# Leaving out 21 idle matmuls: 14 ahead of the first layer and 7 behind the last

## The chip, the cores and the metric

The kernel runs on one NeuronCore of a Trainium2 chip. The metric is the device time of one execution in microseconds (us), median over several executions. The engines are called by short names: PE is TensorE (PEld its weight loads), DVE is VectorE, ACT is ScalarE, POOL is GpSimd, SP is SyncE, which here only issues DMAs.

## The reference, cut to what matters

Four layers run one after the other on x, four sequences of 256 rows by 256 features, all in float32. Layers 0, 2 and 3 are adapters: each sequence picks one of three experts.

```python
h = gelu(x @ W_down[role] + b_down[role])        # 256 -> 128
y = x + h @ W_up[role] + b_up[role]              # 128 -> 256
x = layernorm(y) * gamma[role] + beta[role]
```

Layer 1 is an attention block with two perceptrons of hidden width 1024:

```python
attn_out = softmax((x @ Wq) @ (x @ Wk).T / 16) @ (x @ Wv) @ Wp + bp
cms_out  = gelu(attn_out @ cW1 + cb1) @ cW2 + cb2 + one_hot(code)
modifier = gelu(concat(attn_out, cms_out) @ mW1 + mb1) @ mW2 + mb2
x = clip(x + cms_out + modifier, 0, 1)
```

## The kernel before, in words

Features lie on the 128 partitions, in two halves. The program is one list of steps, `SCHEDULE` (lines 52 to 67), and every engine goes through the same list and takes from it what is its own. Between engines there are only semaphores. Steps are named by kind, then layer and sequence: `D.00` is the down projection of layer 0 for sequence 0 (PE at line 1173, its gelu on ACT at line 768), `U.00` the up projection with the residual added by transposes (lines 1224 and 1229), `RB.00` adds the up bias to the residual, `BC.0` turns the landed rows of biases (line 1155), `N` and `T` are the layer norm and the transposes back (lines 963 and 1256). `MN`, `Y`, `V`, `S`, `E`, `PT` and `A` are the attention; `H1`, `CMS`, `H2A`, `H2B` and `MOD` the perceptrons, which are the bulk of the work between 36 and 168 us. `F` and `G` are the layer norm of the last layer, whose rows go out by DMA (line 683). `x`, `adp`, `mn` and `w` load inputs, adapters and weights.

Most products on PE are made of three passes in a float32 form of reduced precision (fp32r), with each operand split in a high and a low part by ACT, DVE or POOL. Some steps (`D.00`, `D.01`, `D.02`, `D.23`, `D.31`, `D.33` and their `U`) run in plain float32 instead; the trace shows each such matmul as two.

The step `WARM.n` (lines 1144 to 1150) is n matmuls of 128x512 from the buffer `hidden` into a free PSUM bank of the ring. Nothing reads what they write. The first of them waits for POOL, which sets `hidden[:, 0]` to zero (line 692). There are three such steps: `WARM.13` and `WARM.1` in front of `BC.0`, and `WARM.7` at the end of the list, behind the last product of the kernel; there `hidden` holds used values. A PSUM bank of the ring is given to each step by a count over the list (lines 216 to 225), so that leaving steps out may give later ones another bank number.

Of the kernel before, what the change touches and what calls it, by code (L numbers as in the profile page):

```python
# [14 lines left out]
B, S, V = 4, 256, 256  # L15
# [3 lines left out]
E = 3  # L19
# [30 lines left out]


SCHEDULE = """
mn.0 WARM.13 WARM.1 BC.0 mn.1 RB.00 D.00 adp.00 adp.01 RB.01 x.1 BC.1 U.00 D.01 N.00 mn.3 mn.2 U.01 MN.0 T.00
BC.2 N.01 adp.02 MN.1 D.02 RB.02 Y.0 x.2 T.01 U.02 w.6 x.0 adp.03 x.3 S.0 RB.03 N.02 Y.1 w.0 w.10 w.8 E.0 w.7
V.0 S.1 T.02 BC.3 V.1 PT.0 E.1 Y.2 A.0 PT.1 S.2 w.1 A.1 D.03 V.2 adp.21 w.4 H1.00 w.2 H1.01 H1.02 H1.03 adp.20
CB.0 CMS.00 H2A.00 E.2 CMS.01 H1.04 w.3 CMS.02 w.5 U.03 CMS.03 w.11 H1.05 w.9 H1.06 PT.2 CMS.04 N.03 w.16
CMS.05 w.12 H1.07 T.03 CMS.06 CE.0 H2A.01 CMS.07 A.2 H2A.04 w.15 adp.22 H2B.00 H2B.01 w.14 w.18 Y.3 H2A.03 S.3
w.17 H2A.02 MOD.00 E.3 w.13 V.3 H2B.02 H2B.03 H2B.04 MOD.01 PT.3 H2A.06 H2A.05 A.3 MOD.02 adp.30 w.19 H2B.05
H2B.06 H2A.07 MOD.03 H2B.07 Z.01 MOD.04 Z.11 MOD.05 Z.00 MOD.06 H1.10 ZC.0 MOD.07 Z.10 H1.11 H1.12 H1.13 RB.20
CMS.10 CMS.11 D.20 ZC.1 H1.14 H2A.12 U.20 H1.15 RB.21 CMS.12 D.21 CMS.13 H1.16 N.20 adp.31 H1.17 CMS.14 CMS.15  # L60
U.21 T.20 CMS.16 H2A.14 CMS.17 N.21 RB.30 H2A.11 CE.1 H2A.10 H2A.20 H2A.13 H2B.10 adp.33 adp.32 H2B.11 H2B.12
H2B.13 H2A.21 H2A.15 RB.22 T.21 MOD.10 H2B.14 MOD.11 MOD.12 H2A.22 RB.31 H2A.17 RB.32 H2A.16 H2B.15 H2B.16
H2B.17 Z.20 H2B.20 H2A.23 MOD.13 MOD.14 Z.21 H2B.21 MOD.15 MOD.16 ZC.2 MOD.17 H2A.24 H2A.25 H2B.22 H2A.27 D.22
H2B.23 MOD.20 MOD.21 U.22 N.22 H2B.24 D.30 MOD.22 MOD.23 H2B.25 T.22 H2A.26 U.30 RB.23 H2B.26 MOD.24 H2B.27
D.32 F.30 MOD.25 Z.30 Z.31 END.0 END.1 adp.23 U.32 D.23 U.23 F.32 G.30 D.31 N.23 U.31 T.23 F.31 RB.33 G.32
D.33 G.31 U.33 F.33 G.33 WARM.7
"""
PLAIN = ("x", "mn", "w", "BC", "MN", "Y", "S", "E", "V", "PT", "A", "CB", "CE", "END", "WARM", "ZC")

# [1376 lines left out]
```

## Time and profile before

| | |
|---|---|
| median of 3 runs | 187.55 us (187.2 to 187.57) |
| the profiled execution | 187.1 us, its span 185.3 us |
| mean granted clock of PE over the span | 0.997 of full speed |
| busy share of the span | PE 96%, PEld 85%, DVE 55%, ACT 54%, POOL 28% |

The span runs from the first to the last instruction. The page cuts it into 40 slices of 4.6 us; in these two lines of it each digit is a slice, for PE the busy tenths, for PEclk the granted clock in tenths:

```profile
PE   5899999999999999999999999999999999999972
PEclk9999999999999999999999999999999999999998
```

PE's only slices below 8 are the first and the last two.

### The profile page before, as it was taken

What the parts mean: (1) busy time and instruction counts of PE and PEld (TensorE: products, weight loads), DVE (VectorE), ACT (ScalarE), POOL (GpSimd) and SP (SyncE); (2) the same over time, 40 slices, a digit from 0 to 9 for tenths busy, and PEclk for the clock granted to TensorE, in tenths of its full rate; (3) what the DMA queues carried; (4) which work ended last, traced back from release to release, by engine and by line L of the source; (5) the groups of instructions that cost most, each with busy time, mean ns of one, the idle gap of its engine ahead of it and who ended that gap; (6) DMA issues with size and microseconds to landing.
All of it is one profiled execution on the core that took longest, in us unless ns stands there. A gap on an engine that the chain in (4) does not pass through costs nothing.

```text
span 185.3 us, 3099 instructions
## 1 busy us (share of the span) xinstructions
PE 177.8 (96%) x1085; PEld 157.1 (85%) x1085; DVE 102.3 (55%) x255; ACT 99.3 (54%) x200; POOL 51.7 (28%) x67
## 2 busy tenths in 40 slices
PE   5899999999999999999999999999999999999972
PEld 4679999998888888888888889888999999999651
DVE  1249779855666476445212377344751035656794
ACT  3156979497947667375134265336347164375240
POOL 2221075978403898000020000301020002103541
PEclk9999999999999999999999999999999999999998
DMA  5599321257306279200000000000000000000033
GB/s 170 132 302 346 100 79 76 78 154 176 107 8 214 65 158 283 74 0 0 0 0 0 0 4 0 2 0 0 7 0 4 0 0 4 0 0 0 4 111 115
DMA packets 7823, 12.84 MB, mean 69 GB/s; under 512 B 1136, under 2 KB 2176, under 8 KB 7808
## 3 DMA queue, kind: packets, MB, share of 16 engines
q1 hardware_dynamic: 7664, 12.38, 22.2%
q10 hardware_dynamic: 144, 0.26, 0.4%
q8 instruction: 9, 0.15, 0.4%
q14 instruction: 6, 0.05, 0.1%
HBM read 11.59 MB, written 1.05 MB: 68 GB/s over the span
## 4 chain that ended last, share of the span: by engine, by line
PE 87%; DVE 5%; SPq 3%; issue 1%; DMA 1%; ACT 1%; DVEq 0%; ACTq 0%
PE ring L1134 52%; PE acc L1362 12%; PE acc L1385 11%; PE ring L1224 2%; PE ring L1173 2%; PE ring L1229 2%; SPq L657 2%; PE ring L1256 2%; PE ring L1239 2%; DVE res L1099 1%; DVE bn L943 1%; DMA gb<-in_expert_rows 1%; DVE res L1118 1%; PE acc L1347 1%; PE ring L1243 1%
## 5 line engine op out<-in xcount | busy, mean ns | idle before, releaser
L1134 PE MATMUL ring<-attn,w 128*128 128x512 f32 (+1 forms) x240 | 48.4, 348 | 0.0
L746 ACT ACTIVATE hidden<-ring,sv 128x512 fp32r<-128x512 f32 (+1 forms) x40 | 24.2, 606 | 44.8 <-PE ring L1134 24.6
L1026 DVE TENSOR_TENSOR hidden<-ring,hidden 128x512 fp32r<-128x512 f32 (+1 forms) x40 | 23.2, 583 | 43.5 <-ACT ring L747 43.4
L1134 PEld LDWEIGHTS ring<-attn,w 128*128 128x128 f32 x240 | 38.9, 189 | 5.5
L706 POOL TENSOR_TENSOR w<-raw,w 128x512 fp32r<-128x512 f32 x17 | 21.8, 1285 | 28.7 <-DVE w L908 24.6
L720 POOL TENSOR_TENSOR rstd<-veps,mhalf 128x2 f32<-128x2 f32 x12 | 8.3, 692 | 71.2 <-DVE veps L949 71.1
L1134 PE MATMUL ring<-cms,w 128*128 128x256 f32 (+1 forms) x144 | 24.8, 319 | 0.0
L1362 PE MATMUL acc<-hidden,w 128*128 128x512 f32 x96 | 24.4, 394 | 0.0
L1385 PE MATMUL acc<-hidden,w 128*128 128x256 f32 (+1 forms) x132 | 23.3, 322 | 0.0
L747 ACT ACTIVATE ring<-ring,sv 128x512 f32<-128x512 f32 (+1 forms) x40 | 22.9, 573 | 0.0
L1134 PEld LDWEIGHTS ring<-cms,w 128*128 128x128 f32 x144 | 21.1, 190 | 2.0 <-DVE cms L1037 0.2
L1385 PEld LDWEIGHTS acc<-hidden,w 128*128 128x128 f32 x132 | 19.6, 190 | 1.8
L1362 PEld LDWEIGHTS acc<-hidden,w 128*128 128x128 f32 x96 | 17.5, 188 | 3.5 <-issue 0.2
L943 DVE BATCH_NORM_STATS2 bn<-ring 128x6 f32<-128x256 f32 x24 | 9.3, 423 | 3.4 <-PE ring L1229 2.0
L1149 PE MATMUL ring<-hidden 128*128 128x512 f32 x21 | 7.6, 526 | 2.0 <-POOL hidden L692 2.0
L963 DVE TENSOR_SCALAR yn<-ring,mv,rstd 128x256 f32<-128x256 f32 x16 | 7.9, 539 | 1.7 <-POOL rstd L720 1.7
L1149 PEld LDWEIGHTS ring<-hidden 128*128 128x128 f32 x21 | 5.4, 265 | 3.3 <-POOL hidden L692 2.0
L712 POOL TENSOR_SCALAR res<-res,bcol 128x256 f32<-128x256 f32 x6 | 2.8, 477 | 19.1 <-DVE xin L1087 17.2
L1134 PE MATMUL ring<-xmid,mn 128*128 128x256 f32 x54 | 7.7, 289 | 0.0
L768 ACT ACTIVATE act_f<-ring,raw 128x256 f32<-128x256 f32 x6 | 2.8, 470 | 9.1 <-PE ring L1173 9.1
L1134 PEld LDWEIGHTS ring<-xmid,mn 128*128 128x128 f32 x54 | 7.0, 190 | 0.2
L702 POOL TENSOR_SCALAR w<-raw 128x512 fp32r<-128x512 f32 x11 | 6.9, 634 | 0.0
(124 smaller groups left out, 257.6 us busy)
## 6 DMA issues: line engine op xcount, KB each, us to landing
raw<-in_weights SPq DMA_DIRECT2D x24, 256.0 KB, 2.9
raw<-in_adapters SPq DMA_DIRECT2D x8, 256.0 KB, 3.5
raw<-in_adapters SPq DMA_DIRECT2D x4, 261.5 KB, 3.7
gb<-in_expert_rows SPq DMA_DIRECT2D x4, 256.0 KB, 6.1
out_x<-res SPq DMA_DIRECT2D x8, 128.0 KB, 1.8
res<-in_xs SPq DMA_DIRECT2D x3, 256.0 KB, 4.1
res<-in_xs ACTq DMA_DIRECT2D x1, 256.0 KB, 3.4
gb<-in_expert_rows SPq DMA_DIRECT2D x4, 4.0 KB
```

What stands on the lines that cost most here:

```text
L702: pool.tensor_scalar(split_target(i, HI), source(i), 1.0, 0.0, ALU.mult, ALU.add)\
L706: pool.tensor_tensor(split_target(i, LO), source(i), split_target(i, HI).bitcast(F32), ALU.subtract).then_inc(lo_sem["P"], 1)
L720: pool.tensor_tensor(rstd[:, n, i[1], :], veps[:, n, i[1], :], mhalf[:, :], ALU.pow)\
L746: a.activation(hi, src, ACT.Gelu, bias=bias).then_inc(done, 1)
L747: a.activation(whole, src, ACT.Gelu, bias=bias).then_inc(done, 1)
L943: v.bn_stats(bn[:, b, tt, :], up(i, tt)).then_inc(dve_link, 1)
L963: v.tensor_scalar(yn[:, k % 2, tt, :], up(i, tt), mv[:, n, b, tt, 0:1], rstd[:, n, b, tt:tt + 1], ALU.subtract, ALU.mult).then_inc(dve["N_ ...
L1026: v.tensor_tensor(hidden[:, m % HID_SLOTS, LO, 0:w], ring[bank_of[("H1" if phase == 0 else "H2A", i, 0)]][:, 0:w], hidden[:, m % HID_SLOTS ...
L1134: ins = t.matmul(out, l, r, start=(start and n == 0), stop=(stop and n == len(todo) - 1))
L1149: t.matmul(ring[bank_of[(kind, i, 0)]][:, :], hidden[:, 0, HI, 0:P], hidden[:, 0, HI, :], start=True, stop=True)
L1362: ins = t.matmul(acc[:, ft, cols(CHUNKS[c])], w2[:, p, ht, ft * P:(ft + 1) * P], hidden[:, m % HID_SLOTS, q, 0:w], start=(ht == 0 and n == 0),
L1385: ins = t.matmul(sums(g, ft), w4[:, p, ht, ft * P:(ft + 1) * P], hidden[:, m % HID_SLOTS, q, 0:w], start=(first and not (one_bank(g) and ft)),
```

## The change

Three words are taken out of the list of steps. The rest of the list keeps its order (it is only wrapped anew), and no other line changes.

```diff
 SCHEDULE = """
-mn.0 WARM.13 WARM.1 BC.0 mn.1 RB.00 D.00 adp.00 adp.01 RB.01 x.1 BC.1 U.00 D.01 N.00 mn.3 mn.2 U.01 MN.0 T.00
+mn.0 BC.0 mn.1 RB.00 D.00 adp.00 adp.01 RB.01 x.1 BC.1 U.00 D.01 N.00 mn.3 mn.2 U.01 MN.0 T.00 BC.2 N.01
...
-D.33 G.31 U.33 F.33 G.33 WARM.7
+D.33 G.31 U.33 F.33 G.33
```

The order of PE's instructions shows it at two places. At the start of the program before (ring is PSUM, gb the landed rows of biases, raw the landed weights, res the landed input), with the semaphores that each waits for:

```order
0 L1122 UNCONDITIONAL_BRANCH [waits barrier_Pool_Activation_PE_DVE_SP_release]
1 L1149 MATMUL ring<-hidden 128x512 [waits pool_zeros]
2 L1149 MATMUL ring<-hidden 128x512 x13
3 L1155 MATMUL ring<-ident,gb 128x4 [waits rows_landed0,pool_identity]
4 L1155 MATMUL ring<-ident,gb 128x4
5 L1173 MATMUL ring<-res,raw 128x256 [waits x_landed0,raw_landed2]
6 L1173 MATMUL ring<-res,raw 128x256 [waits x_landed0]
7 L1155 MATMUL ring<-ident,gb 128x4 [waits rows_landed1,pool_identity]
```

The same place now:

```order
0 L1122 UNCONDITIONAL_BRANCH [waits barrier_Pool_Activation_PE_DVE_SP_release]
1 L1155 MATMUL ring<-ident,gb 128x4 [waits rows_landed0,pool_identity]
2 L1155 MATMUL ring<-ident,gb 128x4
3 L1173 MATMUL ring<-res,raw 128x256 [waits x_landed0,raw_landed2]
4 L1173 MATMUL ring<-res,raw 128x256 [waits x_landed0]
5 L1155 MATMUL ring<-ident,gb 128x4 [waits rows_landed1,pool_identity]
```

The 14 matmuls on `hidden` are gone, and with them PE's wait for POOL's zeros; every instruction behind them keeps its place and its waits. At the end of PE's program, as the difference of the two (- is before):

```order
 L1229 MATMUL ring<-raw,act_f 128x256 [waits act_D]
 L1229 MATMUL ring<-raw,act_f 128x256
-L1149 MATMUL ring<-hidden 128x512 [waits act_T_hi]
-L1149 MATMUL ring<-hidden 128x512 x6
 L289 UNCONDITIONAL_BRANCH
```

Seven matmuls behind the last product are gone. The orders of DVE, ACT, POOL and SP are the same in both programs.

## Rows read from the trace of the kernel before

**Rows 1.** The page: busy us (share of the span) and instructions of each engine.
```profile
PE 177.8 (96%) x1085; PEld 157.1 (85%) x1085; DVE 102.3 (55%) x255; ACT 99.3 (54%) x200; POOL 51.7 (28%) x67
```
**Rows 2.** Busy time by stretch: length, busy us of engines, PEclk, DMA share, GB/s.
```profile
2.00:4.00 2.00, 2.00 (x5) 1.61 (x6) 0.00 (x0) 0.65 (x2) 0.06 (x1) 1.00 0.96 340
...
8.30:13.50 5.20, 5.06 (x28) 4.08 (x28) 2.45 (x11) 2.45 (x5) 0.75 (x2) 1.00 0.98 307
...
20.00:30.00 10.00, 9.99 (x80) 9.50 (x79) 7.45 (x20) 8.66 (x19) 5.07 (x5) 1.00 0.26 78
30.00:40.00 10.00, 9.89 (x77) 9.41 (x76) 7.60 (x17) 7.19 (x17) 8.64 (x11) 1.00 0.27 85
...
60.00:150.00 90.00, 90.00 (x527) 79.41 (x526) 40.99 (x90) 44.69 (x88) 16.62 (x18) 1.00 0.11 31
150.00:170.00 20.00, 20.00 (x171) 20.00 (x170) 11.82 (x35) 11.56 (x28) 2.31 (x4) 1.00 0.00 1
```
**Rows 3.** All waits of PE: us in total, times, longest us.
```profile
PE ring L1149 <- POOL hidden L692: 2.0, 1, 2.0
PE ring L1173 <- ACT rows_in L793: 0.7, 1, 0.7
PE ring L1155 <- DMA gb<-in_expert_rows: 0.7, 1, 0.7
PE ring L1224 <- ACT res L759: 0.3, 1, 0.3
```
**Rows 4.** Chain of waits, 6 to 16 us: start us, us, what.
```profile
6.11 2.06 DMA gb<-in_expert_rows
8.18 0.14 issue
8.31 0.25 PE ring L1155 x2
...
11.32 0.88 PE ring L1173 x4
12.20 0.02 issue
12.22 0.48 ACT act_f L768
...
13.88 1.43 PE ring L1134 x12
15.30 0.44 PE ring L1256 x4
```
**Rows 5.** Line 1149 between 2.4 and 6.3 us: durations min/median/max ns, starts.
```profile
L1149 PE MATMUL ring<-hidden x10: 628/628/795, 2.0 to 6.0; 128*128 128x512 f32 x10
```
**Rows 6.** Line 1149 between 6.7 and 8 us.
```profile
L1149 PE MATMUL ring<-hidden x4: 389/394/489, 6.4 to 7.2; 128*128 128x512 f32 x4
```
**Rows 7.** Line 1149 between 179 and 184 us.
```profile
L1149 PE MATMUL ring<-hidden x7: 387/395/578, 180.0 to 181.6; 128*128 128x512 f32 x7
```
**Rows 8.** Timeline 0 to 14 us: start, us, engine, line, out<-in, count [idle, releaser].
```profile
8.49 1.13 PE L1173 MATMUL ring<-res,raw 128*128 128x256 f32 x4
...
9.77 0.66 PE L1224 MATMUL ring<-ident,yn 128*128 128x128 f32 x4
...
10.26 1.06 PE L1229 MATMUL ring<-raw,act_f 128*128 128x256 f32 x4
...
11.16 1.03 PE L1173 MATMUL ring<-res,raw 128*128 128x256 f32 x4
...
12.02 0.60 PE L1224 MATMUL ring<-ident,yn 128*128 128x128 f32 x4
...
12.75 1.13 PE L1229 MATMUL ring<-raw,act_f 128*128 128x256 f32 x4
```
**Rows 9.** Timeline 168 to 186 us, around the last matmuls.
```profile
177.76 5.77 SPq L683 DMA_DIRECT2D out_x<-res  x8
...
178.46 1.66 DVE L1118 SCALAR_TENSOR_TENSOR res<-res,rstd,gb 128x256 f32<-128x256 f32 x4
...
179.34 1.03 PE L1229 MATMUL ring<-raw,act_f 128*128 128x256 f32 x4
...
180.02 1.97 PE L1149 MATMUL ring<-hidden 128*128 128x512 f32 x7
...
182.21 0.88 DVE L1118 SCALAR_TENSOR_TENSOR res<-res,rstd,gb 128x256 f32<-128x256 f32 x2
```
**Rows 10.** Busy time by stretch behind the last matmul; the clock is the third last.
```profile
183.50:184.00 0.50, 0.00 (x0) 0.00 (x0) 0.00 (x0) 0.00 (x0) 0.00 (x0) 1.00 0.78 258
184.00:184.50 0.50, 0.00 (x0) 0.00 (x0) 0.00 (x0) 0.00 (x0) 0.00 (x0) 0.60 0.80 264
184.50:185.30 0.80, 0.00 (x0) 0.00 (x0) 0.00 (x0) 0.00 (x0) 0.00 (x0) 0.50 0.01 1
```
**Rows 11.** The page: a group of DMA issues, KB each, us to landing.
```profile
out_x<-res SPq DMA_DIRECT2D x8, 128.0 KB, 1.8
```
**Rows 12.** Line 1173 between 8 and 14 us.
```profile
L1173 PE MATMUL ring<-res,raw x8: 378/379/483, 8.5 to 11.8; 128*128 128x256 f32 x8
```

More of the change, by code:

```diff
@@ L52 @@
 SCHEDULE = """
-mn.0 WARM.13 WARM.1 BC.0 mn.1 RB.00 D.00 adp.00 adp.01 RB.01 x.1 BC.1 U.00 D.01 N.00 mn.3 mn.2 U.01 MN.0 T.00
[L54 to L61, printed above, removed]
+mn.0 BC.0 mn.1 RB.00 D.00 adp.00 adp.01 RB.01 x.1 BC.1 U.00 D.01 N.00 mn.3 mn.2 U.01 MN.0 T.00 BC.2 N.01
+adp.02 MN.1 D.02 RB.02 Y.0 x.2 T.01 U.02 w.6 x.0 adp.03 x.3 S.0 RB.03 N.02 Y.1 w.0 w.10 w.8 E.0 w.7 V.0 S.1
+T.02 BC.3 V.1 PT.0 E.1 Y.2 A.0 PT.1 S.2 w.1 A.1 D.03 V.2 adp.21 w.4 H1.00 w.2 H1.01 H1.02 H1.03 adp.20 CB.0
+CMS.00 H2A.00 E.2 CMS.01 H1.04 w.3 CMS.02 w.5 U.03 CMS.03 w.11 H1.05 w.9 H1.06 PT.2 CMS.04 N.03 w.16 CMS.05
+w.12 H1.07 T.03 CMS.06 CE.0 H2A.01 CMS.07 A.2 H2A.04 w.15 adp.22 H2B.00 H2B.01 w.14 w.18 Y.3 H2A.03 S.3 w.17
+H2A.02 MOD.00 E.3 w.13 V.3 H2B.02 H2B.03 H2B.04 MOD.01 PT.3 H2A.06 H2A.05 A.3 MOD.02 adp.30 w.19 H2B.05 H2B.06
+H2A.07 MOD.03 H2B.07 Z.01 MOD.04 Z.11 MOD.05 Z.00 MOD.06 H1.10 ZC.0 MOD.07 Z.10 H1.11 H1.12 H1.13 RB.20 CMS.10
+CMS.11 D.20 ZC.1 H1.14 H2A.12 U.20 H1.15 RB.21 CMS.12 D.21 CMS.13 H1.16 N.20 adp.31 H1.17 CMS.14 CMS.15 U.21
+T.20 CMS.16 H2A.14 CMS.17 N.21 RB.30 H2A.11 CE.1 H2A.10 H2A.20 H2A.13 H2B.10 adp.33 adp.32 H2B.11 H2B.12
 H2B.13 H2A.21 H2A.15 RB.22 T.21 MOD.10 H2B.14 MOD.11 MOD.12 H2A.22 RB.31 H2A.17 RB.32 H2A.16 H2B.15 H2B.16
```

## The prediction, made before the changed kernel was run

> **What bounds the kernel now.** I read the page's engine totals first. PE is busy 177.8 of 185.3 us [rows 1]. A busy share is an average, so I took the busy time by stretch next: 5.06 of 5.20 us from 8.3 us on, 9.99 of 10 and 9.89 of 10 from 20 to 40 us, 90.0 of 90 from 60 to 150, 20.0 of 20 up to 170 [rows 2]. The reader is to see that from the first real matmul to the tail PE has next to no idle time. The list of waits says the same: PE stands idle four times in all, 2.0 us for the zeroed buffer of the idle matmuls, 0.7 us for the rows of biases, and 0.7 and 0.3 us in the tail [rows 3]. So a microsecond that PE loses early is found again at the end, unless something hides it. DMA is 0.98 busy from 8.3 to 13.5 us [rows 2], but PE never waits there for it.
>
> What lets the real work start is no matmul: the chain of waits has the transfer of the bias rows from 6.11 on for 2.06 us, 0.14 us of issue, then BC.0 at 8.31 [rows 4]. The last of the 14 idle matmuls starts at 7.2 and takes about 0.4 us [rows 6], so it ends at 7.6, ahead of the landing.
>
> **The clock, read from durations.** The clock column says 1.00 up to 184 us [rows 2, 10], but the idle matmuls, all of one shape, contradict it. Ten of them start from 2.0 to 6.0 us, (6.0 - 2.0) / 9 = 0.44 us apart, 628 ns each [rows 5]. The four from 6.4 on take 394 ns [rows 6], as do the seven in the tail, 395 ns, (181.6 - 180.0) / 6 = 0.27 us apart [rows 7]. 512 columns at 1.2 GHz are 0.427 us, at 2.4 GHz 0.213 us. So I take PE to have run at its low level of 1.2 GHz until about 6.6 us and at 2.4 GHz from then on; the column has no record from before the rise and shows 1.00. The rise came 4.6 us after the first idle matmul, with PE working without a break.
>
> **Part 1: the 14 matmuls in front.** Their own 5.6 us lie in the wait for the bias rows and cost nothing now, so taking them out gives nothing back; at most the 0.14 us of issue [rows 4]. What goes with them is the early rise of the clock: PE would be idle until 8.31 and begin the real work at the low level. What that costs depends on T, the time at which the clock rises. I walk through PE's work, in each group the four matmuls' stream time:
>
> - D.00: four matmuls of plain float32, 0.88 us at the high level (the same four of D.01 in the chain, [rows 4]); they double, +0.86. From 8.49 [rows 8] they last until 10.2.
> - BC.1, tiny: about 0.3 us as now, until 10.55. Then four transposes before U.00, 0.44 us as the like ones of line 1256 [rows 4], now 0.88: +0.44, until 11.45. The gelu of D.00 (0.48 us on ACT, as for D.01, [rows 4]) fits in this time, as it did before.
> - U.00: +0.86, until 13.2. D.01: +0.86, until 14.9. Transposes: +0.44, until 15.8; here the pause before U.01 at 12.75, about 0.3 us in which PE waits for the gelu (12.02 + 0.44 = 12.46 against 12.75, [rows 8]), is swallowed: -0.3.
> - U.01: +0.86, until 17.5. Behind it MN.0, 12 matmuls of 1.43 us [rows 4], of 256 columns each: at 1.2 GHz 12 x 0.213 = 2.56, +1.13.
>
> For T I take the only rise there is: 4.6 us after dense work begins, thus 8.49 + 4.6 = 13.1. By then D.00 and the transposes are through at the slow level (+1.30) and U.00 has (13.1 - 11.45) / 2 = 0.8 us of loss: **+2.1 us**. Bounds for T: from below 2.1 us after the start, the quickest change of the clock that a row shows (it fell near 184.1, 2.1 us after the last idle matmul ended at 182.0 [rows 9, 10]), T = 10.6, +0.9 us. From above T = 17, in U.01, if the sparser start delays the rise: 0.86 + 0.44 + 0.86 + 0.86 + 0.44 - 0.3 + (17 - 15.8) / 2 = +3.7 us. Beyond that, if only the stretch from MN.0 on counted, the whole of it begins at 17.5 and T is 22: +3.9 by 17.5 and half of 4.6 more, +6.2.
>
> What of it is hidden later: data and split weights have 2 us more to come, so waits for them could go. The rows leave little to win, 0.12 us of idle PE between 20 and 170 us [rows 2]; I take -0.1. The pauses of the tail are chains of DVE and ACT behind PE's own products and move with it.
>
> The Trainium skill (TensorE: Matmul & The Clock Gate, Part 1) says that for modelling the ramp penalty is under 1% of a typical kernel's span; here that is an estimate of under 1.85 us, and my sum lies a little above it. In the same page, Part 4, the full clock is said not to engage for transposes. The trace disagrees for a clock that is already up: four transposes of 128 columns take 0.44 us and four products of 256 columns 0.88 us [rows 4], the same time per column.
>
> **Part 2: the 7 matmuls in the tail.** PE's last real product streams from 179.34 [rows 9]; the seven run from 180.02 to 182.0, while the end is set by DVE, whose last operation of line 1118 starts at 182.21, and by the DMA out behind it [rows 9]. Nothing waits for PE there, and no product is left for which its clock matters. Do they disturb DVE? DVE's operations of line 1118 take 1.66 / 4 = 0.415 us before them and 0.88 / 2 = 0.44 after [rows 9]. I take 0; bounds -0.1 and +0.1.
>
> **The sum.** 2.1 - 0.1 + 0 = +2.0 us. The profiled execution took 187.1 us and would take 189.1. The median of the runs, 187.55, is 0.45 above it; I add the difference to the median: **189.5 us**.
>
> **The rivals.**
> - The clock rises early (T about 10.6 to 12): for it speaks that PE is 97% busy from 8.3 on, against it that the dense idle matmuls needed 4.6 us. +0.9 to +1.4 less 0.1: about 188.5.
> - It rises late (T from 15 on): a start with transposes and tiny matmuls may be less than what the idle ones gave. +3.7 - 0.1: about 191.1, at the far end 193.7.
> - No change. Either the low level is no matter of what PE did before but passes by itself at some time after the start, here at 6.6 us before the real work; then the removal costs nothing: 187.55. For it: one rise alone cannot show what caused it. Against: the clock fell again when PE had been idle.
> - Faster: the idle matmuls hold back the transfer on which the start depends. They read SBUF while the bias rows come in. If without them that transfer took 1.8 us, as the tail's stores do [rows 11], for 2.06, and the 0.14 us of issue fell away, work would start 0.4 us earlier, and 0.1 is won in the tail: 187.05. That decides only if the clock is up by 8.5 us anyway; each 0.5 us of cold clock costs 0.25 and it is gone by T = 9.5. Against it: DMA moved 340 GB/s beside them and 307 later without them [rows 2].
>
> **How the numbers follow.** Forecast (T from 12 to 15, +1.5 to +2.9) 0.56; early 0.20; late 0.16; no change 0.05; faster 0.03. The sum goes by the forecast. The range takes in most of the early and of the late case: 188.4 to 191.1. Slower by over 0.2% (0.37 us, about what a measurement of this kernel can tell) is the first three: 0.92; within it 0.05; faster 0.03.
>
> **What would show it.** In the changed profile: no line 1149; PE first busy near 8.3 us; the durations of line 1173's first matmuls near 0.6 us instead of 0.379 [rows 12], and D.00 1.7 us long; a rise to full clock near 13 us; from there on stretches as long as before, each about 2.0 us later; the tail from the last product of line 1229 to the end of the span as long as before, within 0.1 us. Wrong would be: D.00 at its old length (then the third or fourth case), a delay that shrinks between 20 and 170 us (hidden work that I did not see), or a rise far from 13.

## The result and the profile after

The changed kernel takes 189.53 us in the median of four executions (189.3 to 190.44), the kernel before 187.51: +2.0 us, a ratio of 1.0114 with a 95% interval of 1.0087 to 1.0142 (here and below the ratio is an estimate over the executions, not the quotient of the two medians). The forecast was 189.5.

The profiled execution took 189.3 us with a span of 187.4, against 187.1 and 185.3. The page of the changed kernel, engine totals and two of the 40-slice lines:

```profile
PE 172.7 (92%) x1064; PEld 153.2 (82%) x1064; DVE 102.3 (55%) x255; ACT 99.6 (53%) x200; POOL 51.7 (28%) x67
...
PE   0299999999999999999999999999999999999970
PEclk9999999999999999999999999999999999999999
```

PE has 21 matmuls and 5.1 us of busy time fewer [rows 1], and the kernel is longer. PEclk reads 9 all along, where before only the last slice read 8. That the clock was low at the start is seen in the durations below. All waits of PE in the changed kernel (us in total, times, longest):

```profile
PE ring L1155 <- DMA gb<-in_expert_rows: 8.3, 1, 8.3
PE ring L1173 <- ACT rows_in L793: 0.8, 1, 0.8
PE ring L1224 <- ACT res L759: 0.3, 1, 0.3
```

PE now waits 8.3 us for the bias rows and begins where it began before; no new wait has come behind it [rows 3]. The chain of waits, start and length in us, of the changed kernel:

```profile
6.20 1.92 DMA gb<-in_expert_rows
8.12 0.14 issue
8.26 0.34 PE ring L1155 x2
8.60 2.00 PE ring L1173 x4
10.60 0.30 PE ring L1155 x2
10.91 1.04 PE ring L1224 x4
11.95 1.41 PE ring L1229 x4
13.36 0.88 PE ring L1173 x4
...
14.27 0.48 ACT act_f L768
...
15.92 1.43 PE ring L1134 x12
17.36 0.44 PE ring L1256 x4
```

And the same stretch of the kernel before, as far as it was not shown:

```profile
8.56 1.06 PE ring L1173 x4
9.62 0.21 PE ring L1155 x2
9.84 0.59 PE ring L1224 x4
10.43 0.89 PE ring L1229 x4
```

This is the whole change, piece by piece: D.00 +0.94, BC.1 +0.09, the transposes +0.45, U.00 +0.52, and a start 0.04 later: +2.04. From D.01 on each piece has its old length, 0.88, 0.48, 1.43 and 0.44 [rows 4]. The step from slow to fast lies within U.00; the durations of line 1173, between 8 and 14 us, show both levels in one line:

```profile
L1173 PE MATMUL ring<-res,raw x8: 378/506/795, 8.5 to 13.8; 128*128 128x256 f32 x8
```

Before, all eight were near 379 ns, with a longest of 483 [rows 12]. The clock record of this trace begins with a rise at 12.93 us; before it was at 6.61. Every later matmul is 2.04 to 2.1 us later than its like before, up to the last one. Nothing of the delay is given back, and since the delay stays the same, the other PSUM bank numbers of the changed kernel cost nothing either. From the start of the last real product's last matmul to the end of the span it is 5.32 us in both traces, with the seven idle matmuls and without them.

### The profile page after: what moved, and what is told of

Its sections match the earlier page's. It is cut to its first block, busy times and chain, and to the rows that moved or that the text cites. A ratio compares the mean times of both kernels' runs of the same rounds, so it can differ in the third digit from the quotient of the medians.

```text
span 187.4 us, 3057 instructions
## 1 busy us (share of the span) xinstructions
PE 172.7 (92%) x1064; PEld 153.2 (82%) x1064; DVE 102.3 (55%) x255; ACT 99.6 (53%) x200; POOL 51.7 (28%) x67
## 4 chain that ended last, share of the span: by engine, by line
PE 87%; DVE 5%; SPq 3%; issue 1%; DMA 1%; ACT 1%; DVEq 0%; ACTq 0%
PE ring L1134 51%; PE acc L1362 12%; PE acc L1385 11%; PE ring L1224 3%; PE ring L1173 2%; PE ring L1229 2%; SPq L657 2%; PE ring L1256 2%; PE ring L1239 2%; DVE res L1099 1%; DVE bn L943 1%; DMA gb<-in_expert_rows 1%; DVE res L1118 1%; PE acc L1347 1%; PE ring L1243 1%
## 5 line engine op out<-in xcount | busy, mean ns | idle before, releaser
L1155 PE MATMUL ring<-ident,gb 4*128 4x4 f32 x8 | 1.3, 227 | 8.3 <-DMA gb<-in_expert_rows 8.3
L1155 PEld LDWEIGHTS ring<-ident,gb 4*128 4x128 f32 x8 | 1.0, 166 | 9.2 <-issue 9.2
L1229 PE MATMUL ring<-raw,act_f 128*128 128x256 f32 x24 | 7.1, 420 | 0.3
```

The source lines that it names most:

```text
L1229: ins = t.matmul(up(i, tt), act_f[:, k % 2, tt * P:(tt + 1) * P], adapter(i, HI)[:, KF * P:KF * P + V], start=False, stop=(wide(i) or tt = ...
```

## The experiments

Each kernel was run beside the kernel before on the same chip. Medians in us, ratios with their 95% interval (e1 to e4 shared one chip, so did e5 to e8, e9 and e10, and e11 and e12):

| kernel | time | before | ratio |
|---|---|---|---|
| e1: front out, tail kept | 189.0 | 187.46 | 1.0083 (1.0069 to 1.0096) |
| e2: tail out, front kept | 187.49 | 187.46 | 1.0009 (0.9996 to 1.0022) |
| e3: 14 in front with 4 columns | 190.27 | 187.46 | 1.0152 (1.0137 to 1.0167) |
| e4: 28 transposes in front | 187.4 | 187.46 | 0.9996 (0.9984 to 1.0008) |
| e5: 7 in front | 189.14 | 187.42 | 1.0089 (1.0062 to 1.0116) |
| e6: 10 in front | 189.42 | 187.42 | 1.0117 (1.0086 to 1.0147) |
| e7: 20 in front | 187.96 | 187.42 | 1.0037 (1.0024 to 1.005) |
| e8: the changed kernel again | 189.87 | 187.42 | 1.0134 (1.0111 to 1.0157) |
| e9: 36 transposes in front | 187.13 | 187.17 | 0.9997 (0.9988 to 1.0006) |
| e10: 20 transposes in front | 189.27 | 187.17 | 1.0113 (1.0084 to 1.0143) |
| e11: the changed kernel, beside e12 | 189.52 | 187.21 | 1.0126 (1.01 to 1.0152) |
| e12: as e1 | 189.7 | 187.21 | 1.0147 (1.012 to 1.0174) |

e3 to e7, e9 and e10 have no idle matmuls in the tail.

### Which of the two parts costs (e1, e2, e11, e12)

```diff
e1, e12
-mn.0 WARM.13 WARM.1 BC.0 mn.1 RB.00 ...
+mn.0 BC.0 mn.1 RB.00 ...
```

> The kernel before without its 14 idle matmuls in front; the 7 in the tail stay. Clock theory (the whole change is that real work from 8.3 us on meets PE at 1.2 GHz until a rise near 13 us): +2.0 us against before, as the changed kernel, with the same walk over lines 1173, 1224 and 1229. Rival (the tail's matmuls carry a part of it): under +1.9, the rest showing in the kernel with only the tail taken out. Rival (the rise comes at a different moment in each execution): from +0.9 to +3.7, with the delay following the rise by about half a microsecond for each.

```diff
e2
-D.33 G.31 U.33 F.33 G.33 WARM.7
+D.33 G.31 U.33 F.33 G.33
```

> The kernel before without its 7 idle matmuls in the tail; the 14 in front stay. Clock theory: nothing waits for PE there, so 0.0 us, within 0.1, and the clock falls earlier behind the last product with no product left to feel it. Rival (the seven matmuls disturb DVE's last operations or the end of the program): 0.1 to 0.3 us faster. Rival (they keep something up for the next execution): slower by up to 2 us, and the front matmuls would start at another clock.

The tail alone gives 1.0009 with an interval about 1; the front alone gives a loss, 1.0083, +1.5 us where the clock theory said +2.0. So e1 was some 0.5 to 0.9 us faster than the changed kernel in its two comparisons, which would fit a cost of having the tail out that only shows where the front is missing. The two were therefore put side by side:

> The changed kernel, side by side on one chip with the kernel that has only the front matmuls taken out. In the earlier comparisons the second cost +1.5 us against before in the median (188.75 to 189.45) and the first +2.0 and +2.5 us (189.09 to 190.49), with different chips and few executions each. Theory that the tail's matmuls cost and give nothing: both medians agree within what the moment of the rise spreads, some 0.5 us, and both lie between +1.5 and +2.5. Rival (with the tail kept, the rise comes earlier in the next execution): this one is again 0.5 us or more slower than the other, in nearly every execution.

> Only the 14 front matmuls taken out, the 7 in the tail kept. Theory that the tail gives nothing: the same median as the changed kernel within 0.5 us, with executions above 189.5 and below 189.2 in both. Rival: 188.7 to 189.5 again in every execution, 0.5 us or more below the changed kernel.

189.52 (188.91 to 190.35) without the tail's matmuls and 189.7 (189.11 to 190.73) with them: the rival wanted the first 0.5 us slower, and it is not; the earlier gap was no larger than the spread between executions. An effect of the tail's seven matmuls on the time is nowhere seen; with the front in place, e2's interval leaves them at most 0.2%. The timeline of e2 has the end of the program without them (start, us, engine, line):

```profile
179.72 0.81 PE L1229 MATMUL ring<-raw,act_f 128*128 128x256 f32 x3
...
182.36 0.88 DVE L1118 SCALAR_TENSOR_TENSOR res<-res,rstd,gb 128x256 f32<-128x256 f32 x2
```

The last two operations of line 1118 take 0.88 us with PE idle as with the seven matmuls beside DVE [rows 9], so the difference of 0.415 to 0.44 us that I had seen there is not theirs. It comes from dividing the busy time of operations that overlap by their number; singly, they take 0.47 to 0.49 us in both places.

### The delay against the moment of the rise (e8, and all traces with a slow start)

> The changed kernel once more, with more executions and a trace of its own. Theory: the delay at each point is what PE's work lost until the rise; if the rise comes at another time than the 12.9 us of the first trace, the delay is larger or smaller by half of the difference while plain float32 work runs: 1.3 us for T = 11.7, 3.1 us for T = 15.2. Rival (the rise is fixed by the work done and always near 13): 2.0 us again in every execution.

The six executions took 189.09 to 190.49 us, a spread of 1.4 us where the kernel before beside it has 0.56 (187.19 to 187.75); so it is not 2.0 us in every execution, as the rival had it. Its own trace, line 1173 between 8 and 13 us and the chain of waits:

```profile
L1173 PE MATMUL ring<-res,raw x4: 634/634/795, 8.8 to 10.3; 128*128 128x256 f32 x4
...
8.57 0.34 PE ring L1155 x2
8.92 2.00 PE ring L1173 x4
10.92 0.30 PE ring L1155 x2
11.22 1.04 PE ring L1224 x4
12.27 1.38 PE ring L1229 x4
13.65 0.88 PE ring L1173 x4
```

and that of e1:

```profile
8.62 2.00 PE ring L1173 x4
10.62 0.30 PE ring L1155 x2
10.92 1.05 PE ring L1224 x4
11.97 1.71 PE ring L1229 x4
13.67 0.88 PE ring L1173 x4
```

In every trace with a slow start the first three pieces are the same to 0.01 us, and U.00 differs: 1.38 here, 1.41 in the changed kernel's first trace, 1.71 in e1. The rise falls in U.00, in e1 just behind it, in the first matmul of D.01. In e8 a part of the delay is something else: the bias rows landed 0.3 us later, so D.00 began at 8.85 instead of 8.53. With that taken off, the delay of the work follows the rise. The start is that of D.00's first matmul (8.49 before), the rise is from each trace's clock record, the loss is the delay of D.01's second matmul against before, less the delay of the start:

| trace | D.00 starts | rise | slow for | loss | loss per us |
|---|---|---|---|---|---|
| e3 | 8.37 | 12.07 | 3.70 | 1.66 | 0.45 |
| e8 | 8.85 | 13.18 | 4.33 | 1.98 | 0.46 |
| changed kernel | 8.53 | 12.93 | 4.40 | 2.01 | 0.46 |
| e12 | 8.53 | 13.02 | 4.49 | 2.05 | 0.46 |
| e5 | 8.78 | 13.40 | 4.62 | 2.12 | 0.46 |
| e11 | 8.78 | 13.49 | 4.71 | 2.16 | 0.46 |
| e1 | 8.55 | 13.55 | 5.00 | 2.30 | 0.46 |

Seven traces lie on one line. A microsecond at 1.2 GHz costs 0.46 us: nearly the half that the two levels give, and less in part because BC.1 does not double (0.30 us for 0.21). Between the traces the half is there: from e3 to e1 the start is slow for 1.30 us more, and 0.64 us more is lost. This, with the doubled durations, is what shows that the loss is the clock's and no wait's.

### What raises the clock (e3, e4)

```diff
e3
-mn.0 WARM.13 WARM.1 BC.0 ...
+mn.0 WARM.14 BC.0 ...
...
-                        t.matmul(ring[bank_of[(kind, i, 0)]][:, :], hidden[:, 0, HI, 0:P], hidden[:, 0, HI, :],
+                        t.matmul(ring[bank_of[(kind, i, 0)]][:, 0:4], hidden[:, 0, HI, 0:P], hidden[:, 0, HI, 0:4],
```

> 14 idle matmuls in front as before, but with 4 columns instead of 512, so that PE has its first instructions at 2.0 us and next to no work until 8.3; no idle matmuls in the tail. Theory that the work raises the clock: as without them, +2.0 us (rise near 13). Rival, that the low level simply lasts some 4.6 us from PE's first instruction, whatever it does: rise near 6.6 us, 0.0 us.

Line 1149 of e3, between 1 and 8 us, and a stretch of its busy times (length, busy us of PE, PEld, DVE, ACT, POOL, clock, DMA):

```profile
L1149 PE MATMUL ring<-hidden x14: 353/353/373, 2.0 to 4.8; 128*128 128x4 f32 x14
...
6.00:7.00 1.00, 0.00 (x0) 0.00 (x0) 0.00 (x0) 0.00 (x0) 0.43 (x1) 1.00 0.43 94
```

The 14 little matmuls end at 5.1 us, no rise comes near 6.6, and the kernel takes 190.27. The trace is of the fastest of five executions, 188.8; the other four took 190.25 to 190.48, +2.8 to +3.0 us where the theory said +2.0, and no trace shows why. So the low level does not last a set time from PE's first instruction. They are not "next to no work", as I had expected: each waits for its weight load (0.33 us long, PEld busy without a break from 2 to 4 us), and one starts every 0.21 us. Whether the smaller work or the pause behind it made the difference, e3 cannot tell; e5 and e6 keep the shape and change the pause.

```diff
e4
-mn.0 WARM.13 WARM.1 BC.0 ...
+mn.0 WARM.28 BC.0 ...
...
-                    if nth("WARM", i) == 1:
-                        t.wait_ge(pool_zero, 2)
+                    t.wait_ge(pool_ident, 1)
...
-                        t.matmul(ring[bank_of[(kind, i, 0)]][:, :], hidden[:, 0, HI, 0:P], hidden[:, 0, HI, :],
-                                 start=True, stop=True)
+                        t.transpose(ring[bank_of[(kind, i, 0)]][:, 0:P], ident[:, :], ident[:, :])
```

> The front matmuls are replaced by 28 idle transposes of the 128x128 identity (plain float32), none in the tail. At 1.2 GHz a transpose takes 0.213 us, so they cover 28 x 0.213 = 6.0 us from about 1.5 us on. Theory that any PE work counts, transposes too: rise after some 4.6 us, near 6.2 us, transposes at 0.109 us from then on, 0.0 us against before. Rival, that transposes don't count: they stay at 0.213 us and real work starts at 1.2 GHz, +2.0 us or more. The Trainium skill (TensorE: Matmul & The Clock Gate, Part 4) says that the full clock does not engage for transposes; by it the second holds.

Its line 1148, the idle transposes, in two stretches, up to 4.5 us and from 4.8 us on:

```profile
L1148 PE MATMUL ring<-ident x14: 421/421/476, 1.5 to 4.3; 128*128 128x128 f32 x14
...
L1148 PE MATMUL ring<-ident x14: 272/273/357, 4.6 to 6.1; 128*128 128x128 f32 x14
```

From 421 ns to 273 ns, (4.3 - 1.5) / 13 = 0.215 us apart and then (6.1 - 4.6) / 13 = 0.115: the transposes alone bring the clock up, and they run at it. The kernel takes 187.4 us, as before. The sentence of the Trainium skill (TensorE: Matmul & The Clock Gate, Part 4), that the full clock does not engage for transposes, does not hold here; the measurement decides. The rise came at 4.73 us, 3.2 us after their first, where the idle matmuls had needed 4.6 us; in e2 the same 14 matmuls, begun at 1.99, brought it only at 7.92. The moment of the rise is different from trace to trace, so one trace cannot rank two kinds of work.

### How much in front, and when it must end (e5, e6, e7, e9, e10)

```diff
e5, e6, e7 (n = 7, 10, 20)
-mn.0 WARM.13 WARM.1 BC.0 ...
+mn.0 WARM.n BC.0 ...
```

> 7 idle matmuls in front instead of 14, none in the tail. At 1.2 GHz they end near 2.0 + 7 x 0.427 = 5.0 us, then PE is idle until 8.3. Theory that the rise needs more than 3 us of work: no rise, the real work starts at 1.2 GHz, +2.0 us at most and less if the early work brings the rise forward. Rival, that 3 us of work is enough: rise near 6.6 us while idle, 0.0 us.

> 10 idle matmuls in front, none in the tail. They end near 2.0 + 10 x 0.427 = 6.3 us, just before the rise that 14 of them had at 6.6. If work up to that moment counts, the rise comes near 6.6 and the cost is 0.0 us; if the last 0.3 us matters, it fails in some executions or in all: +2.0 us.

> 20 idle matmuls in front, none in the tail. The first 10 take 4.6 us, the other 10 some 0.23 us each, so they end near 8.9 us and BC.0 starts there instead of at 8.3. Theory (they cost their own time only where they reach past the landing of the bias rows): +0.6 us. Rival (a longer filled start also gives a better clock than 14 do): less than that, or faster.

Seven in front do not save it, nor do ten: 188.62 to 189.94 and 188.66 to 190.25, at least 1.2 us above the kernel before in each of the four executions of both. Against the changed kernel on the same chip (e8, 189.87) the medians are 0.4 to 0.7 us lower, less than the spread between executions. e6's trace shows what goes wrong. The timeline of its BC.0 (in brackets PE's idle time before it and what ended it), then busy times by stretch; behind POOL's stand the granted clock, the DMA share and GB/s:

```profile
7.88 0.26 PE L1155 MATMUL ring<-ident,gb 4*128 4x4 f32 x2 [1.32 <-DMA gb<-in_expert_rows]
...
4.00:6.00 2.00, 2.00 (x7) 1.52 (x5) 1.12 (x2) 0.63 (x1) 0.51 (x1) 1.00 0.12 46
6.00:7.00 1.00, 0.56 (x2) 0.00 (x0) 0.00 (x0) 0.00 (x0) 0.59 (x1) 1.00 0.51 134
...
8.20:9.70 1.50, 1.32 (x7) 0.88 (x7) 0.92 (x4) 0.34 (x1) 0.00 (x0) 1.00 0.89 323
9.80:11.00 1.20, 1.20 (x6) 1.11 (x7) 0.33 (x2) 0.58 (x3) 0.00 (x0) 0.50 0.94 271
11.00:13.00 2.00, 2.00 (x6) 1.64 (x5) 0.49 (x2) 0.36 (x1) 0.00 (x0) 0.50 1.08 338
13.30:15.00 1.70, 1.57 (x10) 1.18 (x9) 0.76 (x4) 0.99 (x2) 1.09 (x2) 1.00 0.77 193
```

The idle matmuls end at 6.6 us, the clock has risen at 6.36, PE pauses until 7.9, D.00 runs fast, and then the clock is granted at 0.50 (1.2 GHz) from 9.77 to 13.18 us by the clock record: from the transposes of U.00 until within D.01, although PE has had only short waits since 7.9. So the loss comes when the pause is over. Here the clock column shows the low level, since this trace has a record from before it.

It is tempting to put the fall down to the length of the pause: 14 matmuls end at 7.6 us (8.2 in e2), 0.7 us before BC.0 or less. But the timeline of e4 has a longer pause than e6, 1.76 us for 1.32, behind transposes that end at 6.3 us:

```profile
8.10 0.25 PE L1153 MATMUL ring<-ident,gb 4*128 4x4 f32 x2 [1.76 <-DMA gb<-in_expert_rows]
```

In that trace the clock does not fall, and none of ten executions loses (187.1 to 187.7). So what decides whether the clock falls is not the length of the pause alone, and no run here settles what it is.

With 20 matmuls the kernel takes 187.96 us, +0.54 where I had reckoned +0.6. The timeline of e7's one trace, which is of its fastest execution (187.43), with the rise at 5.46 us:

```profile
8.34 0.28 PE L1155 MATMUL ring<-ident,gb 4*128 4x4 f32 x2
...
9.94 0.25 PE L1155 MATMUL ring<-ident,gb 4*128 4x4 f32 x2 [0.26 <-DMA gb<-in_expert_rows]
```

The 20 end at 8.4 us and BC.0 starts 0.03 us later than before; the trace's delay of 0.33 us comes from BC.1, which waited for its bias rows. That the slower executions lose by idle matmuls that reach past the landing fits the reckoning (it took the rise at 6.6 us), but no trace shows it.

```diff
e9, e10 (n = 36, 20; otherwise as e4)
-mn.0 WARM.28 BC.0 ...
+mn.0 WARM.n BC.0 ...
```

> 36 idle transposes in front, none in the tail; the candidate for a kernel faster than before. In the kernel with 28 of them they began at 1.52 us, 0.47 us ahead of the idle matmuls, and the clock rose at 4.73. Theory: where the rise comes early, 36 end near 7.2 us and cost nothing; where it comes as late as 7.9 us (seen once with the 14 matmuls) all but a few run at 0.213 us, the rise is still covered, and they end near 8.8 us instead of leaving real work cold. So the same median as before within 0.1 us. Rival (a start half a microsecond earlier saves executions with a late rise): 0.2 us faster in the median.

> 20 idle transposes in front, none in the tail. From 1.52 us on at 0.213 us each they end near 5.9 us, or at 5.3 if the clock rises at 4.7 as it did with 28. Theory that the rise needs work up to its moment, which differs between executions: in some of them the clock rises and stays up (0.0 us), in others it rises and falls again during the pause or doesn't rise at all (+1.5 to +2.4 us), so a wide spread between 187.2 and 190 us. Rival, that some fixed amount of work (14 to 15 transposes, 3.2 us) is enough: 0.0 us in every execution.

36 transposes give 187.13 against 187.17: no gain, so no version was found that beats the kernel before. 20 of them end at 5.7 us and lose in all six executions (188.39 to 190.18). The rival for e10 misses. The theory had some executions with the clock staying up, and there is none among the six; that it rises and falls again is right, but in its trace, as in e6's, the fall comes behind the pause (PE works again from 8.02 us on):

```profile
8.30:8.60 0.30, 0.30 (x2) 0.27 (x3) 0.25 (x2) 0.00 (x0) 0.00 (x0) 1.00 0.64 251
8.70:9.70 1.00, 1.00 (x4) 0.44 (x2) 0.62 (x2) 0.00 (x0) 0.00 (x0) 0.50 1.06 371
9.80:12.00 2.20, 2.20 (x10) 1.93 (x10) 0.33 (x2) 1.38 (x3) 0.00 (x0) 0.50 0.91 306
12.10:13.00 0.90, 0.90 (x6) 0.79 (x5) 0.36 (x2) 0.00 (x0) 0.00 (x0) 1.00 1.11 340
```

e4 shows one more limit of the start. Its chain of waits begins with another transfer than before:

```profile
7.12 2.42 DMA gb<-in_expert_rows
9.55 0.14 issue
9.68 0.25 PE ring L1153 x2
9.94 0.59 PE ring L1222 x4
```

(From line 1149 on its lines have numbers lower by two: these are BC.1 and the transposes.) PE started D.00 0.2 us earlier than before, and then stood before the bias rows of the second sequence, which landed at 9.5; D.01 came 0.07 us later than before. In e2, e6 and e7 BC.1 waited for its rows too. An earlier first landing alone buys nothing there.

## Why the prediction was right, and where its steps missed

- **The 14 in front give nothing back.** Right: BC.0 at 8.26 for 8.31.
- **The clock at the start was low, though the column said 1.00.** Right, by the 634 ns of e8, the 421 ns of e4, and the 0.50 rows of e6.
- **D.00 +0.86.** Too small: +0.94, and +0.09 more in BC.1, of which I had said that it stays as it was. The first matmul of D.00 starts its successor 0.587 us later (0.320 before), the others 0.427. The transposes were right, +0.45 for +0.44. U.00 began at 11.74, not at 11.45; 0.1 us of that was in the walk itself, which gave D.00 0.88 us where its piece of the chain had 1.06 before.
- **T = 13.1.** It was 12.93, and with U.00's later start that made 0.52 us of loss in it instead of 0.8. The misses, 0.2 too little before U.00 (with the start's 0.04), 0.3 too much in it and the 0.1 of the next point, nearly cancelled. That T came so close is luck as well: it took the 4.6 us of one trace as if they were fixed, and with the same idle matmuls the rise came 3.5 (e7), 4.4 (e6) and 5.9 us (e2) after the first. Part of the exactness of the result is luck too: over seven slow starts the rise lay between 12.07 and 13.55, and single executions of the changed kernel took 188.91 to 190.49.
- **-0.1 hidden later.** Wrong: the delay is +2.04 at D.01 and +2.07 at the last matmul. Nothing is hidden.
- **The tail 0.** Right: e2 at 1.0009, e11 beside e12, and 5.32 us from the last real matmul to the end in both traces.
- **The bounds.** Some were summed wrongly: T = 17 gives +3.8 us and T = 22 +6.3, not +3.7 and +6.2, and T = 12 gives +1.6 before the 0.1 is taken off, not +1.4. And PE's waits in the list are not all its idle time: the 0.3 us before U.01, which the prediction uses itself, are not among them. Neither touches the forecast.
- **The rivals.** The early rise (T up to 12) was nearly met in e3 only; the late one (from 15) may lie behind the executions near 190.4, but no trace was of one of those, so this stays open. That the low level passes by itself fell with the changed kernel and e3. The faster case had a flaw of its own: an earlier first landing can be held at BC.1, as e4 shows.
- The Trainium skill's ramp penalty of under 1% (TensorE: Matmul & The Clock Gate, Part 1) was exceeded, if by little: 1.14% (0.87 to 1.42), and 1.34% (1.11 to 1.57) in e8; the estimate by it had come out a little under the sum.

## What to carry to other kernels

Where PE waits for the first data, fill the wait with idle matmuls up to the landing: here they cost nothing in time that was lost anyway, and without them each microsecond of real work at the low clock costs 0.46 us at the end of a kernel that PE bounds throughout. Let it reach close to the landing: 7 or 10 matmuls or 20 transposes, which ended 1.3 us or more before the real work, saved little or nothing, and while 28 transposes that ended 1.8 us before it did hold, no run shows why. Idle work behind the last product did nothing. Read the clock at the start of a trace from the durations of equal matmuls, since the clock column knows nothing before its first record.

## What the runs showed of the hardware

- Transposes raise PE's clock and run at its high level: 421 ns, then 273 ns, each (e4).
- The clock can fall while PE is busy again, after a pause that has already ended: PE at work from 7.9 us, the clock at 0.50 in the stretches from 9.8 to 13 us (e6), and in e10 at work from 8.0 us and at 0.50 from 8.7 on. A pause of 1.32 us came before it in e6; behind one of 1.76 us, in e4, it did not fall.
- The moment of the rise is not that of the kernel: with the same 14 idle matmuls from 1.99 us on it came at 6.61 (before) and 7.92 (e2), with 10 and 20 of them at 6.36 (e6) and 5.46 (e7), and with transposes from 1.52 on at 4.73 (e4) and 5.18 (e9). In the seven traces with a slow start the loss goes with this moment; that the spread of all the other executions has the same cause is likely, not shown.
- At 1.2 GHz the first matmul of D.00 takes 795 ns against 634 for the next ones, in every slow start; the first of U.00, which has transposes right before it, takes 634 ns (627 in e3).
